# A convolution with log-polar pooling: box sums in place, edges zeroed in each step, another order of the first images

**Profiler page.** The page is one execution under the profiler, slowest core; times in us unless marked ns, Lnnn a source line. Parts: engine busy times, 40 slices in busy tenths (PEclk is TensorE's granted clock), DMA queues, the critical chain, the costliest instruction groups (busy, mean ns, idle before and its releaser), DMA issues.

```text
span 1617.2 us, 22814 instructions
## 1 busy us (share of the span) xinstructions
PE 1461.5 (90%) x8518; PEld 1458.7 (90%) x8518; DVE 1443.0 (89%) x1327; ACT 658.6 (41%) x721; POOL 121.0 (7%) x160
## 2 busy tenths in 40 slices
PE   9999999999999999999999999999999999993000
PEld 9899999999999999999999999999999999993000
DVE  8999999999999999999999999999999999996432
ACT  3334444444333444434343344433434344444432
POOL 1000000000000000000000000000000000000000
PEclk9999999999999999999999999999999999996555
DMA  7355555565455555555545555455554566579999
GB/s 222 88 133 140 144 129 129 131 147 131 122 120 134 147 137 128 127 133 140 131 113 123 145 146 136 125 127 139 137 126 110 132 147 158 155 237 424 425 425 402
DMA packets 65352, 268.76 MB, mean 166 GB/s; under 512 B 7616, under 2 KB 7616, under 8 KB 65344
## 3 DMA queue, kind: packets, MB, share of 16 engines
q1 hardware_dynamic: 39744, 160.53, 30.3%
q0 software_dynamic: 20736, 82.45, 25.7%
q10 hardware_dynamic: 4864, 25.69, 3.8%
HBM read 218.07 MB, written 50.58 MB: 166 GB/s over the span
## 4 chain that ended last, share of the span: by engine, by line
PE 83%; DVE 5%; DMA 4%; ACTq 3%; ACT 3%; issue 1%; SPq 0%; DVEq 0%; POOLq 0%
PE acc L724 28%; PE acc L725 28%; PE acc L723 28%; ACTq L462 3%; ACT phase L459 2%; DMA phase<-y_dram 2%; DVE phase L467 1%; DMA ends<-x_wide 1%; DVE pooled_split L468 1%; DMA row<-x_wide 1%; DMA out<-phase 1%; ACT m_copy L416 0%; DVE y_stage L467 0%; DVE inner_split L468 0%; DVE row L467 0%
## 5 line engine op out<-in xcount | busy, mean ns | idle before, releaser
L398 ACT ACTIVATE pooled_split<-phase 128x1456 fp32r<-128x1456 f32 x192 | 274.1, 1428 | 637.7 <-DVE phase L467 637.2
L468 DVE TENSOR_TENSOR pooled_split<-phase,pooled_split 128x1456 fp32r<-128x1456 f32 x192 | 315.1, 1668 | 0.3 <-ACT pooled_split L398 0.3
L723 PE MATMUL acc<-pooled_split,w_first 128*128 128x364 f32 x768 | 252.3, 329 | 1.5 <-DVE pooled_split L468 1.4
L724 PE MATMUL acc<-pooled_split,w_first 128*128 128x364 f32 x768 | 252.9, 329 | 0.0
L725 PE MATMUL acc<-pooled_split,w_first 128*128 128x364 f32 x768 | 252.8, 329 | 0.0
L725 PE MATMUL acc<-pooled_split,w_outer 128*128 128x364 f32 x768 | 252.7, 329 | 0.0
L723 PE MATMUL acc<-pooled_split,w_outer 128*128 128x364 f32 x768 | 252.1, 328 | 0.5 <-DVE pooled_split L468 0.5
L724 PE MATMUL acc<-pooled_split,w_outer 128*128 128x364 f32 x768 | 252.5, 329 | 0.0
L723 PE MATMUL acc<-inner_split,w_inner 128*128 128x392 f32 (+1 forms) x640 | 216.4, 338 | 3.0 <-DVE w_inner L510 3.0
L723 PE MATMUL acc<-inner_split,w_first 128*128 128x392 f32 (+1 forms) x640 | 217.8, 340 | 0.7 <-DVE inner_split L468 0.5
L725 PE MATMUL acc<-inner_split,w_inner 128*128 128x392 f32 (+1 forms) x640 | 217.3, 340 | 0.0
(11 more groups left out here) (82 smaller groups left out, 2222.6 us busy)
## 6 DMA issues: line engine op xcount, KB each, us to landing
row<-x_wide SPq DMA_DIRECT2D x64, 558.0 KB, 3.7
row<-x_wide POOLq DMA_DIRECT2D x64, 558.0 KB, 7.5
ends<-x_wide SPq DMA_DIRECT2D x64, 504.0 KB, 3.9
ends<-x_wide POOLq DMA_DIRECT2D x64, 504.0 KB, 6.5
x_pad<-x SPq DMA_DIRECT2D x64, 392.0 KB, 3.1
y_dram<-y_stage SPq DMA_DIRECT2D x31, 784.0 KB, 5.5
phase<-y_dram SPq DMA_DIRECT2D x30, 784.0 KB, 23.6
out<-phase ACTq DMA_DIRECT2D x30, 784.0 KB, 33.3
```

The source lines that it names most:

```text
L398: nc.scalar.activation(view(pooled_split, 2 * j * PAIR, (1, PAIR)), view(phase2, POOLED_LOW + 2 * j * PAIR, (1, PAIR)), ACT.Copy)\
L468: sub = lambda out_, a, b: nc.vector.tensor_tensor(out_, a, b, ALU.subtract)
L723: nc.tensor.matmul(place, hi_w, hi_in, start=start, stop=False)
L724: nc.tensor.matmul(place, lo_w, hi_in, start=False, stop=False)
```

**Old kernel.**

| what | value |
|---|---|
| time, median of 3 runs | 1618.82 us (1618.82 to 1619.4) |
| the profiled execution: its own time, and its span | 1618.86 us, 1617.2 us |
| busy over the span: PE, DVE, ACT, POOL | 90%, 89%, 41%, 7% |
| from 600 to 1000 us: PE, DVE busy | 400.00 us, 376.87 us |
| PE waits for DVE up to 160 us (in order of time) | 0.81, 2.95, 0.58, 0.52, 0.49, 0.19 us |
| one DVE operation of 128x256, at 7.91 us | 0.42 us |
| mean rate of all DMA over the span | 166 GB/s |

**Computes.**

```python
def log_pooling(x):          # twelve 9x9 averages for each pixel
    y = conv(x.reshape(B * C, 1, H, W), MASKS, (1, 1), [(PAD, PAD), (PAD, PAD)])
    y = y.reshape(B, C, BH, BW, H, W).transpose(0, 1, 4, 2, 5, 3)
    return y.reshape(B, C, BH * H, BW * W)
xp = log_pooling(x)
out = conv(xp, w_conv1, (BH, BW), 'VALID') + conv(x, w_center, (1, 1), 'VALID')
out = out + b_center[None, :, None, None]
mean, var = out.mean(axis=(0, 2, 3), keepdims=True), out.var(axis=(0, 2, 3), keepdims=True)
out = (out - mean) * rsqrt(var + EPS)
out = out * gamma[None, :, None, None] + beta[None, :, None, None]
return relu(out + x)
```

**Patch.** The tiles box4 and box3 are gone. The sum box3 is written into row3 and the sum box4 into row3v, and the edges that these overwrite are set to zero on VectorE in each step. The tile spare grows by (W + 2)(2H + 6) elements for it, and one more place is loaded in front of the last image. The pivot is made on ScalarE from the accumulated output of an activation. In the steps of the second half of the channels from the second image on, three_columns comes ahead of lo_of_sums. For the first image, ends is loaded ahead of the second part of the weights.

```diff
--- before.py
+++ after.py
@@ -54,7 +54,7 @@
     assert HALF_PLANE == U * (H - 2)
     PAIR = 4 * HALF_PLANE
 
-    ROW3_H, ROW3V_H, BOX4_H, BOX3_H = H + 3, H + 5, H + 3, H + 4
+    ROW3_H, ROW3V_H = H + 4, H + 5
 
     ROW2_H = ENDS_H = TALL_PITCH
     X_PAD = (W + 4) * H
@@ -85,13 +85,11 @@
 
             w_stage = reused("w_stage", CH * RAW * CHANNELS)
 
-            spare = reused("spare", 2 * PAIR + 4 * HALF)
+            spare = reused("spare", 2 * PAIR + 4 * HALF + (W + 2) * (2 * H + 6))
             w_first = reused("w_first", 2 * TAPS * CHANNELS, F32R)
             row2 = reused("row2", (W + 3) * ROW2_H)
             row3 = reused("row3", (W + 2) * ROW3_H)
             row3v = reused("row3v", (W + 2) * ROW3V_H)
-            box4 = reused("box4", (W + 2) * BOX4_H)
-            box3 = reused("box3", (W + 2) * BOX3_H)
             ends = reused("ends", W * ENDS_H)
             d03 = reused("d03", 2 * U * TALL)
             INNER = 6 * HALF
@@ -152,8 +150,6 @@
                 return view(x_pad, 2 * H, (X_PAD, CH), (1, HW))
             return view(phase2, (2 * d - 1) * PLACE, (HW, CH), (1, HW))
 
-        pivot_stats = sb("pivot_stats", CH * 2 * 6)
-        pivot_moments = sb("pivot_moments", CH * 2)
         minus_pivot = sb("minus_pivot", CH)
         sums = sb("sums", 2 * CH * IMAGES)
         totals = sb("totals", 2 * CH)
@@ -227,7 +223,7 @@
 
         block = ctx.enter_context(nc.Block())
 
-        ZEROED = 12
+        ZEROED = 10
 
         @block.gpsimd
         def _(pool):
@@ -235,9 +231,8 @@
             for edge in (std[:, :], pooled_split[:, 0:HALF],
                          x_pad[:, 0:2 * H], x_pad[:, (W + 2) * H:X_PAD + 2 * H], x_pad[:, X_PAD + (W + 2) * H:],
                          view(d03, 0, (TALL, 2 * U), (TALL - 1, 2)),
-                         view(row3, 0, (ROW3_H, W + 2)), view(row3, H + 1, (ROW3_H, W + 2), (1, 2)),
-                         view(row3v, 0, (ROW3V_H, W + 2), (1, 2)), view(row3v, H + 3, (ROW3V_H, W + 2), (1, 2)),
-                         view(box3, 0, (BOX3_H, W + 2)), view(box3, H + 3, (BOX3_H, W + 2))):
+                         view(row3, 0, (ROW3_H, W + 2)), view(row3, H + 1, (ROW3_H, W + 2), (1, 3)),
+                         view(row3v, 0, (ROW3V_H, W + 2), (1, 2)), view(row3v, H + 3, (ROW3V_H, W + 2), (1, 2))):
                 if edge.dtype == F32R:
                     edge = edge.bitcast(F32)
                 nc.gpsimd.memset(edge, 0.0).then_inc(zeroed, 1)
@@ -329,9 +324,9 @@
             load_x(0, 0)
             load_weights(0, 0)
             begin_sum(0, 0, row2, W + 3, row2_begun)
+            begin_sum(0, 0, ends, W, ends_begun)
+            sp.wait_ge(row2_ready, 16)
             load_weights(0, 1)
-            sp.wait_ge(row2_ready, 16)
-            begin_sum(0, 0, ends, W, ends_begun)
             load_x(0, 1)
             load_weights(1, 0)
             load_weights(1, 1)
@@ -346,11 +341,11 @@
             sp.wait_ge(y_saved, 16 * (LAST - 3))
             load_places(0, 1)
             image_steps(LAST - 1)
-            load_places(1, 3)
+            load_places(1, 4)
             image_steps(LAST, last=True)
 
             sp.wait_ge(y_saved, 16 * LAST)
-            load_places(3, AFTER_STAGE)
+            load_places(4, AFTER_STAGE)
             sp.wait_ge(pooled_done, PAIRS * (CH * IMAGES - 1))
             load_places(AFTER_STAGE, AFTER_FIRST)
             sp.wait_ge(pooled_lo_ready, PAIRS * CH * IMAGES)
@@ -408,9 +403,18 @@
                                          view(acc, (MBANK + CH * m) * BANK, (BANK, CH), (1, U), (U, H)), ACT.Copy)\
                         .then_inc(m_copied, 1)
 
+            def make_pivot():
+
+                for o in range(CH):
+                    act.wait_ge(y_ready, o + 1 + FREE)
+                    wait_from_one(act, pivot_ready, o)
+                    nc.scalar.activation(view(m_copy, 0, (1, HW)), view(y_stage, o * HW, (1, HW)), ACT.Identity,
+                                         scale=-1.0 / HW, accum_out=minus_pivot[:, o:o + 1])\
+                        .then_inc(pivot_ready, 1)
+
             def measure(image, o):
                 act.wait_ge(y_ready, CH * image + o + 1 + FREE)
-                act.wait_ge(pivot_ready, 1)
+                act.wait_ge(pivot_ready, CH)
                 for kind, function in enumerate((ACT.Identity, ACT.Square)):
                     wait_from_one(act, y_measured, MOMENTS * image + KINDS * o + kind)
                     nc.scalar.activation(view(m_copy, 0, (1, HW)), view(y_stage, o * HW, (1, HW)), function,
@@ -424,16 +428,16 @@
                     if c == 0 and not first:
                         copy_middle(image - 1)
                     split_inner(s)
-                    if c == 1 and not first and not second:
+                    if c == 1 and not first:
                         measure(image - 1, 1)
                     if first:
                         split_weights(c, range(len(GROUPS)))
                         act.wait_ge(warmed_up, 1)
                     for j in range(PAIRS):
                         split_pooled(s, j)
-                        if second and c == 1 and j > 0:
-                            measure(image - 1, j - 1)
-                    if c == 0 and not first and not second:
+                    if second and c == 0:
+                        make_pivot()
+                    if c == 0 and not first:
                         measure(image - 1, 0)
 
             act.sem_inc(m_copied, FREE)
@@ -530,18 +534,6 @@
                     y = view(y_stage, o * HW, (H, 2), (2 * H, U), (1, H))
                     add(y, view(acc, 2 * o * BANK, (BANK, 2), (H, U), (1, H)), y).then_inc(y_ready, 1)
 
-            def make_pivot():
-                dve.wait_ge(y_ready, CH + FREE)
-                for o in range(CH):
-                    for half in range(2):
-                        link(nc.vector.bn_stats(pivot_stats[:, (2 * o + half) * 6:(2 * o + half + 1) * 6],
-                                                y_stage[:, o * HW + half * HALF:o * HW + (half + 1) * HALF]))
-                for o in range(CH):
-                    link(nc.vector.bn_aggr(pivot_moments[:, 2 * o:2 * o + 2],
-                                           pivot_stats[:, 12 * o:12 * o + 12]))
-                nc.vector.tensor_scalar(minus_pivot[:, :], view(pivot_moments, 0, (2, CH)), -1.0, None, ALU.mult)\
-                    .then_inc(pivot_ready, 1)
-
 
             def pooled_place(s, j, first, *dims):
                 wait_from_one(dve, pooled_done, PAIRS * s - PAIRS + j + 1)
@@ -558,7 +550,7 @@
 
                 u, h = PAIR_SHAPE[2]
                 return add(pooled_place(s, 2, m * PAIR // 2, (HALF_PLANE, 2), (h, u), (1, h)),
-                           view(box3, BOX3_H + 1 + 4 * m, (BOX3_H, 2), (2 * BOX3_H, u), (1, h)),
+                           view(row3, ROW3_H + 1 + 4 * m, (ROW3_H, 2), (2 * ROW3_H, u), (1, h)),
                            view(ends, RIM - 2 + 6 * m, (ENDS_H, 2), (2 * ENDS_H, u), (1, h)))
 
             def lo_of_pooled(s, j):
@@ -602,6 +594,9 @@
                 s = CH * image + c
                 dve.wait_ge(x_loaded[c], 16 * (image + 1))
                 dve.wait_ge(row2_ready, 16 * (s + 1))
+
+                nc.vector.memset(view(row3, H + 1, (ROW3_H, W + 2), (1, 2)), 0.0)
+                nc.vector.memset(view(row3v, 0, (ROW3V_H, W + 2), (1, 2)), 0.0)
                 add(view(row3, 1, (ROW3_H, W + 2), (1, H)), view(row2, 4, (ROW2_H, W + 2), (1, H)),
                     columns(c, 0, 1, W + 2)).then_inc(row3_ready, 1)
                 dve.wait_ge(row3_ready, s + 1)
@@ -609,19 +604,21 @@
                     view(row3, 1, (ROW3_H, W + 2), (1, H + 1))).then_inc(row3v_ready, 1)
 
             def boxes(s):
+
                 dve.wait_ge(row3v_ready, s + 1)
-                add(view(box4, 0, (BOX4_H, W + 2), (1, H + 3)), view(row3v, 0, (ROW3V_H, W + 2), (1, H + 3)),
+                three = view(row3, 1, (ROW3_H, W + 2), (1, H + 2))
+                add(three, view(row3v, 1, (ROW3V_H, W + 2), (1, H + 2)), three).then_inc(box3_ready, 1)
+                dve.wait_ge(box3_ready, s + 1)
+                add(view(row3v, 0, (ROW3V_H, W + 2), (1, H + 3)), view(row3v, 0, (ROW3V_H, W + 2), (1, H + 3)),
                     view(row3v, 2, (ROW3V_H, W + 2), (1, H + 3))).then_inc(box4_ready, 1)
-                add(view(box3, 1, (BOX3_H, W + 2), (1, H + 2)), view(row3v, 1, (ROW3V_H, W + 2), (1, H + 2)),
-                    view(row3, 1, (ROW3_H, W + 2), (1, H + 2))).then_inc(box3_ready, 1)
 
             def first_sum(s):
                 dve.wait_ge(box4_ready, s + 1)
-                pooled_sums(s, 0, box4, 0, 4 * BOX4_H + 3, BOX4_H, row2, 0, 5 * ROW2_H + 8, ROW2_H)
+                pooled_sums(s, 0, row3v, 0, 4 * ROW3V_H + 3, ROW3V_H, row2, 0, 5 * ROW2_H + 8, ROW2_H)
 
             def second_sum(s):
                 dve.wait_ge(box3_ready, s + 1)
-                pooled_sums(s, 1, box3, 4, 4 * BOX3_H - 4, BOX3_H, row2, 8, 5 * ROW2_H - 8, ROW2_H)
```

(13 more changed lines are left out.)

**Predicted.** The prediction took TensorE to set the pace in the middle and the DMA engines to bound the tail; 2.2 us at the start plus 1.9 us in the tail, 4.1 us, took 1618.8 to 1614.7 us, range 1611.5 to 1617.8.

**Outcome.** Slower: a run takes 1.3% more time than it did.

The kernel became slower: 1640.65 us (1638.55 to 1643.23, 4 runs) against 1619.03 us (1618.82 to 1619.4, 4 runs), a ratio of 1.0131 with an interval of 1.0118 to 1.0144. The profiled execution has a span of 1638.0 us, 20.8 us more than before.

A forecast was written before the change was run, and what follows sets the result against it.

The forecast's parts named there:

- the start: First images: earlier load of ends and the pivot on ScalarE shorten TensorE's waits behind VectorE, together 2.2 us saved.
- the tail: End of the run, bound by DMA engines: one 784 KB load more ahead of the full stretch saves 1.9 us.
- the cost of the memsets and the box sums that follow one another: VectorE, each image: four memsets at 0.15 us and two waiting box sums at 0.1 us, 0.8 us an image.
- the 1.58 us wait: VectorE's wait for ScalarE's split, once an image; the new order in the second half of the channels was to fill it.
- The middle: Middle of the run, TensorE busy 400.00 of 400 us: was not to move, as VectorE had time spare.
- The spare 2.5 us an image on VectorE: VectorE's two idle waits an image mid-run, 0.93 us for TensorE's last product and 1.58 us for ScalarE's split, taken as spare.
- the one way to a slower kernel that the prediction named: Memsets and serial box sums at 3.0 us an image pass VectorE's spare 2.5, about 1630 us; slower by over 0.2% given 0.04.

**Why the prediction was wrong.**

The main cause: in the second half of the channels the change puts the sum of three columns, which needs the row2 load, ahead of the low part of the differences, which TensorE needs. The load came only just in time before. VectorE now waits 2.7 us for it once an image (75.9 us in 28 waits), the low part starts 4.6 instead of 1.6 us after the differences, and VectorE's work and the load make a loop of 45.77 us an image where TensorE needs 45.08. With only that order put back the kernel took 1614.48 us instead of 1640.65; with the order kept and row2 in two tiles, so that it loads earlier, 1611.95 us.

- Right: the start, by 2.2 us forecast. An earlier load of ends was to bring TensorE 1.6 us forward at its wait for w_inner and still 1.0 us two steps later, and the pivot on ScalarE was to remove TensorE's later waits of 0.5, 0.5 and 0.2 us. With the new order taken back and all else changed, the matmul behind the w_inner wait starts 1.8 us earlier (41.43 against 43.26 us; the wait itself is as long), the one behind the next wait 1.2 us earlier (77.91 against 79.07), and the three later waits are gone. TensorE's last product ends 3.9 us earlier (1464.7 against 1468.6), more than these steps account for; the rest is open. The store of image 30's y, which the tail waits for, is issued 2.9 us earlier (1429.58 against 1432.46).
- Right: the tail. One more load ahead of the full stretch was to save 1.9 us. From that store to the end of the span it took 182.5 us instead of 184.7, 2.2 us less. No run moves that load alone; but in the new order too it is 183.5 us with the load moved and 185.2 us without. Start and tail together are 5.1 us of the span in the kernel with the order taken back, and 4.8 us of the time (from 1619.23 to 1614.48 us), against a forecast of 4.1 us.
- Right in size: the cost of the memsets and the box sums that follow one another. It was put at 0.8 us an image and was 0.57 us on VectorE (33.65 against 33.08 us from the start of three_columns in the second half to the end of the second sum in the next first half). That it costs nothing held only where TensorE sets the time. In the loop it counts in full: the new order cost 11.2 us in the kernel before, without this work, and with this work in it 26.2 us (1640.65 against 1614.48 us).
- Wrong, and the step that decided: "The new order in the second half of the channels also fills the 1.58 us wait. The middle should not move." The wait for ScalarE was filled with an operation that had a wait of its own. The spare 2.5 us an image on VectorE were read as time that any work may use; but 1.58 of them stood in front of the reader of row2 and were what hid its load. They were not spare in the old order either: where VectorE had not caught up with TensorE, its round of an image with that wait in it took 44.08 us in the kernel before (137.75 to 269.99 us, 3 images), 1.0 us less than TensorE's 45.08. The prediction looked at what VectorE waits for, and not at when the input of the moved operation lands. In the kernel before the adding load of row2 is issued at 576.66 us, its profile page gives 7.5 us for it in the median, and its reader starts at 584.94: 0.8 us of room, against 3.3 us by which the reader was moved ahead. That was readable without the result.
- Wrong too: the one way to a slower kernel that the prediction named. It had the memsets and box sums cost 1.5 us a step; they cost about 0.3, and the row2 load was not among the causes weighed.

The DMA: Bandwidth & Descriptors page of the Trainium skill, Rules for kernel authors, advises to issue a DMA early, compute, and wait on its semaphore late. The traces agree: with the reader early VectorE waited for row2 28 times from 160 to 1440 us, with it late once.

**What to carry to other kernels.**

Before an operation is moved ahead to fill a wait, look when each of its inputs lands: find the issue of its load, add the length of the transfer, and compare with the reader's new start, not with the old one. An idle stretch of an engine that is not the bottleneck may be what hides a transfer whose start that same engine releases. Add up such loops (work, then load, then work) per round and compare them with the bottleneck's time; here 45.08 us of TensorE, 44.7 of VectorE's round with the change in the old order, and 45.1 of the loop in the new order without the memsets lay within 1% of each other, and each 0.1 us above TensorE's time costs 3 us over 31 images.

**What the runs showed of the hardware.**

The load that adds into its destination took 7.5 us for 558 KB in the median, the plain load of the same tile 3.6 us (the profile page of the kernel after), so most of the 12.2 us from freed to ready is the adding load. Not all of that belongs to the adding itself. In the kernel with two row2 tiles, where the adding load of ends is issued 12.1 us behind that of row2 and not 3.4 us (564.35 and 576.46 us, against 583.95 and 587.32 in the kernel after), the median was 5.7 us; the plain load took 4.4 us there. Which of the other transfers makes the difference no run separates. The issues, bytes and median us from issue to landing, in the kernel after and then with two tiles:

```profile
row<-x_wide POOLq DMA_DIRECT2D x64, 558.0 KB, 7.5
```

```profile
row<-x_wide POOLq DMA_DIRECT2D x64, 558.0 KB, 5.7
```

The page DMA: Bandwidth & Descriptors of the Trainium skill, Anatomy of one DMA, fits a DMA from GpSimd as about 2.0 us and its bytes at 436 GB/s, an estimate of 3.3 us for 558 KB. The plain load, issued by SyncE, is near it with 3.6 us; the adding one took 5.7 to 7.5 us.

A wait can cost TensorE more than its length. With the new order alone in the kernel before, TensorE waited 2.28 us up to 93.58 us. Its granted clock was 1.00 from 90 to 94 us, 0.66 from 94 to 96 and 0.50 (the 1.2 GHz level) from 96 to 98, where matmuls followed each other every 0.32 us instead of 0.17, and 0.98 from 98 to 100. Behind the wait of 2.21 us in the last image it fell to 0.50 as well (1458 to 1460 us). In the middle of the kernel after, where TensorE waited 1.3 us at most, the clock was 1.00.

```profile
96.00:98.00 2.00, 2.00 (x8) 2.00 (x7) 2.00 (x3) 0.00 (x0) 0.00 (x0) 0.50 0.00 0
```

A memset of 60 elements on VectorE took 0.11 us, and the memset behind it began 0.07 us after it (545.85 and 545.92 us). One pair more in each step, two pairs an image, added 0.28 us to an image. That is little beside an operation of 256 elements (0.42 us), and still 9.0 us in the whole kernel when it lay in the loop.
